# A two-layer graph network: another order for the early windows' work, and for the transfers between the layers

### Which function is being tuned?

```python
h = relu(layernorm(x))
support = h @ W0
x = x + segment_sum(support[src] * edge_weight[:, None], dst)      # first layer

h = relu(layernorm(x))
h1 = h @ W1.T + b
deg = 1 + number of edges with this dst
norm = deg[row] ** -0.5 * deg[col] ** -0.5                         # edges and self-loops
x = x + segment_sum(norm[:, None] * h1[col], row)                  # second layer
```

### What was edited?

It has four parts. On the sync engine the counts of a quad are stored right after its sums, ahead of the weight stores and row loads. On VectorE `support_share` (moments of later rows), the chunk one-hots, the own selection, `later_windows` and `scale_shift` stand ahead of `further`, the next quad's first one-hots and the second part of the quad, which moves into the next turn. On ScalarE the square root `std` stands ahead of the counts and the eviction of the quad. Between the layers all five transposing loads stand ahead of the store of tile 18 and of the loads of x1, and the store and the load of the degrees are issued by GpSimd, behind its last work, and no longer by the sync engine.

```diff
--- before.py
+++ after.py
@@ -503,9 +503,6 @@
                 sp.wait_ge(win_lo, n + 1)
                 for z in range(2):
                     sp.dma_start(a_dram[z, n], parked[:, z]).then_inc(a_out, 16)
-
-            def park_counts(n):
-
                 sp.wait_ge(c_lo, n + 1)
                 for z in range(2):
                     sp.dma_start(c_rows[z][:, :, n * RQ:(n + 1) * RQ], c_parts[:, z]).then_inc(c_out[0], 16)
@@ -542,12 +539,9 @@
                     sp.wait_ge(own_ready, len(OWN_AT))
                     sp.wait_ge(table_ready, 2)
                     fetch_parked(0)
-                if w > 0:
-                    park_counts(w - 1)
             sp.wait_ge(sup_out, T)
             sp.dma_start(xt[:, 0, :], x[0:P, :]).then_inc(xt_in[0], 16)
             park_quad(PQ - 1)
-            park_counts(PQ - 1)
             fetch_parked(1)
             for k in range(2):
                 sp.wait_ge(w_out[k], 16 * KD)
@@ -614,24 +608,17 @@
                 for z in range(2):
                     load_w1(f, z)
             sp.wait_ge(agg_ready, T - 1)
-            store_x1(last, 0)
-            sp.wait_ge(deg_ready, 1)
-            sp.dma_start(deg_dram.rearrange("t p -> p t"), deg[:, 0:T], allow_slow_non_contiguous=True).then_inc(deg_out, 16)
             sp.wait_ge(win_lo, NQ)
             sp.wait_ge(c_out[0], 32 * (PQ + T - PRE))
             sp.wait_ge(c_out[1], 32 * (T - PRE))
-            load_first_parts(0, 0)
+            for j in range(HJ):
+                load_first_parts(0, j)
+            store_x1(last, 0)
             for s in range(2):
                 sp.wait_ge(x1_out[s], 16 * last)
             for k in range(4):
                 sp.wait_ge(sup_free, k + 1)
                 load_x1(k)
-                load_first_parts(0, k + 1)
-                if k == 0:
-                    sp.wait_ge(deg_out, 16)
-                    flat = deg_dram.rearrange("t p -> (t p)")
-                    sp.dma_start(deg[0:RW, T:2 * T], flat[0:N].rearrange("(t p) -> p t", p=RW),
-                                 allow_slow_non_contiguous=True).then_inc(degu_in, 16)
             sp.wait_ge(agg_ready, T)
             sp.wait_ge(x1_out[0], 16 * (T // 2))
             load_x1(4)
@@ -853,6 +840,13 @@
                              of=PRE_STEPS if q == QPT - 2 else None)
                 counts_of(QPT * td + q, td, q)
             last_left(NQ - 1, QPT - 1)
+            pool.wait_ge(deg_ready, 1)
+            pool.dma_start(deg_dram.rearrange("t p -> p t"), deg[:, 0:T], allow_slow_non_contiguous=True).then_inc(deg_out, 16)
+            pool.wait_ge(deg_out, 16)
+            flat = deg_dram.rearrange("t p -> (t p)")
+            pool.dma_start(deg[0:RW, T:2 * T], flat[0:N].rearrange("(t p) -> p t", p=RW),
+                           allow_slow_non_contiguous=True).then_inc(degu_in, 16)
+
         @block.vector
         def _(dve):
             steps = [0]
@@ -1234,18 +1228,17 @@
             powers(bank[1][:, 0:1], 0, 1)
             nc.vector.tensor_scalar(scale_of[:, 0:1], sc[:, 8:9], 2.0 ** 13, None, ALU.mult).then_inc(w_pow, 1)
             for w in range(PQ):
-                hots_of(w, 1, 2) if w > 0 else None
+                if w > 0:
+                    hots_of(w, 0, 1)
+                    early_second_part(w - 1)
+                    hots_of(w, 1, 2)
                 sup_left(w + STEP0 - 1)
                 hots_of(w, 2, 8)
                 for g in W1_AT.get(w + STEP0, ()):
                     split_left(g)
+                support_share(w)
                 if w + STEP0 == HOTS_AT:
                     chunk_one_hots()
-                further(w, 2)
-                if w + 1 < PQ:
-                    hots_of(w + 1, 0, 1)
-                early_second_part(w)
-                support_share(w)
                 if w + STEP0 in OWN_AT:
                     own_select(w + STEP0)
                 if w + STEP0 == SELECT_AT:
@@ -1254,6 +1247,8 @@
                     later_windows()
                 if w in MOMENTS_AT:
                     scale_shift(MOMENTS_AT[w])
+                further(w, 2)
+            early_second_part(PQ - 1)
             own_hots(PRE_STEPS, 0, PRE_STEPS - 1, 2)
             for t in range(PQ + STEP0 - 1, T):
                 sup_left(t)
@@ -1567,11 +1562,11 @@
                     tables_out(t)
                 w = t - STEP0
                 if 0 <= w < PQ:
+                    if w in MOMENTS_AT:
+                        std(MOMENTS_AT[w])
                     if w > 0:
                         early_counts_first(w - 1)
                     early_window_out(w)
-                    if w in MOMENTS_AT:
-                        std(MOMENTS_AT[w])
             sup_first(T - 1)
             early_counts_first(PQ - 1)
 
```

### What does the profiler show before the change?

The page is one execution under the profiler, slowest core; times in us unless marked ns, Lnnn a source line. Parts: engine busy times, 40 slices in busy tenths (PEclk is TensorE's granted clock), DMA queues, the critical chain, the costliest instruction groups (busy, mean ns, idle before and its releaser), DMA issues.

```text
span 1489.1 us, 23949 instructions
## 1 busy us (share of the span) xinstructions
PE 1424.4 (96%) x7586; PEld 846.5 (57%) x7587; DVE 899.7 (60%) x1804; ACT 507.8 (34%) x922; POOL 453.1 (30%) x865
## 2 busy tenths in 40 slices
PE   3989999999999999999999997989999999999999
PEld 2445455456666666666676664446446446446455
DVE  7788785653777776677767662873552452542542
ACT  7545555522444445455455541610000000000000
POOL 2247565432555555555555550000000000000000
PEclk9999999999999999999999998999999999999999
DMA  8303443251544535454545558937308008017002
GB/s 308 114 20 60 105 89 36 28 83 49 97 79 71 96 72 104 86 96 80 109 75 92 100 95 139 264 91 155 98 9 217 29 19 206 29 33 193 29 2 83
DMA packets 427818, 139.14 MB, mean 93 GB/s; under 512 B 397705, under 2 KB 409993, under 8 KB 427669
## 3 DMA queue, kind: packets, MB, share of 16 engines
q1 hardware_dynamic: 427669, 137.43, 42.0%
HBM read 53.46 MB, written 53.52 MB: 72 GB/s over the span
## 4 chain that ended last, share of the span: by engine, by line
PE 67%; issue 12%; DVE 6%; SPq 5%; POOL 4%; DMA 2%; POOLq 2%; ACT 1%; ACTq 0%; DVEq 0%
PE pair L1801 24%; PE pair L1888 18%; PE pair L1948 14%; PE pair L1688 6%; PE pair L1700 4%; SPq L587 3%; DVE own_w L1365 1%; POOLq L766 1%; DMA h<-in_L_gnn_W 1%; SPq L592 1%; POOL deg_acc L787 1%; POOL fbuf L769 1%; POOL fbuf L771 1%; DMA x_scratch<-xt 1%; POOL fbuf L780 1%
## 5 line engine op out<-in xcount | busy, mean ns | idle before, releaser
L1801 PE MATMUL pair<-h,area 128*128 128x512 f16 x2400 | 542.7, 379 | 0.0
L1801 PEld LDWEIGHTS pair<-h,area 128*128 128x128 f16 x2400 | 342.9, 147 | 147.3
L1888 PE MATMUL pair<-area,h 128*128 128x500 f16 x1600 | 340.7, 376 | 9.6 <-DVE h L1302 9.4
L1888 PEld LDWEIGHTS pair<-area,h 128*128 128x128 f16 x1600 | 157.0, 98 | 192.5 <-issue 13.6
L787 POOL TENSOR_TENSOR deg_acc<-deg_acc,area 128x320 f32<-128x320 f32 x160 | 139.7, 873 | 276.0 <-DVE area L1124 274.5
L1948 PE MATMUL pair<-wmat,area 128*125 128x512 f16 x960 | 211.5, 382 | 4.5 <-DVE area L1345 4.5
L1418 ACT ACTIVATE area<-pair 128x320 f32<-128x320 f32 x160 | 70.1, 438 | 329.8 <-PE pair L1700 327.6
L1622 ACT ACTIVATE area<-pair,sc 128x500 f16<-128x500 f32 x40 | 27.1, 677 | 450.0 <-PE pair L1888 450.0
L1948 PEld LDWEIGHTS pair<-wmat,area 128*125 128x125 f16 x960 | 131.7, 138 | 81.7 <-issue 7.3
L792 POOL TENSOR_TENSOR aux<-area,aux 128x320 f16<-128x320 f32 x144 | 147.6, 1025 | 0.0
L1700 PE MATMUL pair<-slots 128*128 128x120 f16 (+1 forms) x1152 | 112.5, 235 | 20.4 <-DVE slots L1061 18.0
(11 more groups left out here) (208 smaller groups left out, 1263.4 us busy)
## 6 DMA issues: line engine op xcount, KB each, us to landing
c_scratch<-aux SPq DMA_DIRECT2D x72, 320.0 KB, 4.5
xt<-in_x SPq DMA_DIRECT2D x19, 512.0 KB, 3.6
x_scratch<-xt SPq DMA_DIRECT2D x19, 512.0 KB, 4.7
xt<-x_scratch SPq DMA_DIRECT2D x20, 448.0 KB
out_x<-xt SPq DMA_DIRECT2D x19, 448.0 KB
h<-x_scratch SPq DMA_DIRECT2D x4, 2048.0 KB, 10.3
h<-in_x SPq DMA_DIRECT2D x5, 1024.0 KB, 6.2
h<-in_L_gnn_W SPq DMA_DIRECT2D x4, 1024.0 KB, 11.4
```

What stands on the lines that cost most here:

```text
L1801: last = pe.matmul(sum_pair(e)[:, half * H:(half + 1) * H], wts(e)[:, q, :, k], hpart(k, r)[:, half * H:(half + 1) * H], start=k == q == r ...
L1888: ins = pe.matmul(sums_of(c, f), hpart(k, q)[:, f * P:(f + 1) * P], counts, start=first and q == 0, stop=last and q == 1, skip_group_check ...
```

### How fast was the old version?

| | before |
|---|---|
| median of 3 runs | 1490.42 us (1487.72 to 1490.92) |
| the profiled execution: time, span | 1490.92 us, 1489.1 us |
| granted clock of TensorE, mean | 0.989 |
| PE busy | 1424.4 us (96%) |
| DVE busy | 899.7 us (60%) |
| ACT busy | 507.8 us (34%) |
| POOL busy | 453.1 us (30%) |
| PE busy in 100 to 200, 200 to 300 us | 92.09, 94.22 us |
| PE busy in 900 to 1000 us | 87.25 us |

### What was expected?

TensorE was taken to bound nearly all of the span, so only its idle places could gain. From 1490.4 us, 4 us (early windows) and 3.5 us (between layers: 2 - 4.5 - 1) came off: about 1483 us, range 1471 to 1498.

### Faster or slower?

Run time went up by 0.94%.

| | before | after |
|---|---|---|
| median (range) | 1490.67 us (1487.72 to 1492.35), 4 runs | 1502.62 us (1501.31 to 1504.87), 4 runs |
| ratio after to before | | 1.0094, 95% interval 1.0076 to 1.0113 |
| profiled execution: time, span | 1490.92, 1489.1 us | 1509.67, 1507.9 us |
| granted clock, mean | 0.989 | 0.984 |
| PE busy | 1424.4 us | 1422.7 us |

The kernel is slower, by about 12 us. The profiled execution after lies 7 us above the median, so its trace shows the loss rather too large. TensorE is as busy as before; what is new is idle time. The starts of the products are those of the timeline; the 327.55 us given above for the first dense product comes from the chain of work that ended last, and the timeline has it at 327.39 us.

What follows compares the result with a forecast made beforehand.

Steps and rivals of the forecast that it cites:

- The change takes this store off the queue: Between the layers: the 10 KB degree store no longer blocks the x1 load; first rows estimated 2 us later, behind five transposes.
- strongest rival: Between the layers: degree store still slows transposes on shared engines, first rows some 15 us later, about 1498 us; slower given 0.25.
- The 2 us: Between the layers: estimated delay of the first x1 rows, and PE with them, from five transposes and a row store ahead.
- The term of the first stage: Early windows: work moved into VectorE's 25.6 us wait was to save 4 us of PE's 13.3 us idle time.
- sends the counts out before the weight stores: Early windows: part of the change named in the forecast of the first stage, with no cost of its own given.
- VectorE's wait for the eviction: Early windows: 25.6 us before line 1124, into which moments, own_select and later_windows were to be put.
- ScalarE's 16.3 us of waits for the scales: Early windows, before line 1458: claimed to shrink from 16.3 us because the moments no longer follow the eviction.
- A term that came out by luck: Second layer: earlier transposes and bias let VectorE's norms end before PE, removing 4.52 us wait; about 1 us low clock saved.

### Why was the prediction wrong?

The forecast was 1483 us, 7.5 us faster; the kernel took 1502.62 us, 12 us slower (ratio 1.0094, 1.0076 to 1.0113).

**The main cause.** The store and the load of the degrees, some 10 KB each in elements of 4 bytes, run on GpSimd's queue beside the transposing DMAs and the loads, and slow them. With only these two transfers moved to GpSimd's queue the kernel took 1500.72 us against 1489.51 us, as much as with the whole rearrangement between the layers (1500.83 us). With that rearrangement in place and the degrees moved as 80-byte rows it took 1478.03 us: the five transposes were then issued in 12.22 us instead of 31.75 us, and TensorE waited 5.63 us for the second layer instead of 24.88 us. In the changed kernel's own trace the transposes took 36.41 us and TensorE waited 30.74 us, against 9.44 us before.

**The step that failed: "The change takes this store off the queue", so the first rows of x1, the first layer's result, land 2 us later.** The store left the sync engine's queue, and slowed the transposes from the other one. I had read its 20.1 us to landing as a blocked queue, and put the five transposes at the 12.99 us of a stretch where nothing slow was in flight. In the changed kernel the first rows came 25.65 us later, 4.4 us of it from the first stage; TensorE's wait grew by 21.3 us where the sum had 2 us. The Trainium skill (DMA: Bandwidth & Descriptors, "Issuing engines are not separate DMA queues") says that DMAs of the sync, scalar and GpSimd engines run on the same 16 DMA engines and interleave. The trace agrees: 36.41 us for the transposes beside the degrees. The prediction named this course as its strongest rival, that the degree store still slows the transposes, and gave it 15 us and 1498 us (15 us in place of 2 us in its own sum makes 1496 us); it was still too small.

**The 2 us were too few even without a slow transfer.** With the degrees as 80-byte rows, the first rows of x1 reached ScalarE at 920.11 us in the new order, behind all five transposes, and at 909.73 us in the old one, behind one transpose, in traces whose first layers end 0.3 us apart (the degrees go by GpSimd's queue in the first and by the sync engine's in the second). The medians were 1478.03 us (0.9909 of the kernel before, 0.9880 to 0.9938) and 1475.20 us (0.9882, 0.9860 to 0.9903), so no gain of the new order shows.

**Why the second queue is worse than the first.** Before, the same two transfers were in flight too, in one queue with the others, and they were not free: as 80-byte rows on that queue the kernel took 1475.20 us against 1491.84 us. On a queue of their own they cost 11 us more. What is seen is that the first three transposes then took 42.6 us to issue and not 32.7 us, and that the degrees' load was issued 8.5 us earlier, as soon as the store had landed. Whether the second queue or the earlier moment does it is not settled by these runs. The Trainium skill (DMA: Bandwidth & Descriptors, "Queues, rings and completion order") states that each DMA engine takes turns between queues, a whole packet at a time; that would fit, but no run here shows the turns.

**The term of the first stage: 4 us gained; measured about 5 us lost.** This stage builds the sums and counts of the first 16 quads. Its three parts of the change alone took 1494.19 us against 1489.51 us. The step that failed is that the prediction put no price on the part that "sends the counts out before the weight stores". The counts wait for GpSimd's remainder, so each weight store behind them goes out later, and ScalarE, in program order, waits for it before it writes the next weight block: 38.2 us of waits in the changed kernel, none before. With only this order of the sync engine changed, the kernel took 1497.53 us against 1491.84 us, and TensorE waited 19.2 us in this stage instead of 13.5 us; ScalarE's new waits there were 18.2 us for the weight stores and 11.5 us for the stores of the sums. That the order costs this is shown; the way from ScalarE's waits to TensorE's is argued. VectorE's wait for the eviction did fall, from 25.6 to 11.9 us, as I had said; new waits of 17.8 us (weight blocks) and 16.7 us (own selection) took its place. ScalarE's 16.3 us of waits for the scales were to shrink and were 17.3 us.

**A term that came out by luck.** The wait of 4.52 us ahead of the first product with the weights went, and 192 of these products took 41.8 us instead of 44.3 us; the sum had these at 4.5 and 1 us. The reason given was that the transposes and the bias would land earlier. VectorE started its norms, which stand behind the bias, 9.86 us later than before; the wait went because TensorE came to these products still later, having started the second layer 25.65 us later. In the old order with the degrees as 80-byte rows the wait was gone as well, and there VectorE did start earlier, at 962.29 us instead of 978.25 us. In these runs the earlier bias came with the form, and not with the new order.

### What carries over to other kernels?

Look at a DMA's landing time beside its bytes before you move it: 10 KB that needs 20 us may be slow by its form, and moving it to another engine's queue may only change whom it slows. Try the form first: rows instead of elements took the store from about 20 us to 4.4 us and the kernel down by 17 us. These rows left the second layer's degrees wrong, so the 17 us are what a right layout without the element-wise transfers could gain, and no run here has one. And when the order of one in-order queue is changed, follow each transfer that now stands behind a new wait to the engine that waits for its completion.

### What was not expected of the hardware?

- Element-wise transfers of 10 KB on GpSimd's queue made five transposing DMAs take 31.75 to 36.41 us to issue, against 12.22 us beside the same bytes in rows. They cost more on a second queue (1500.72 us) than in line with the others (1489.51 us).
- With only the form changed, the store of the degrees on GpSimd's queue landed after 19.9 us in elements of 4 bytes and after 3.4 us in rows of 80 bytes. The 19.9 us were measured beside the transposes; what it takes alone is not shown. The Trainium skill (DMA: Bandwidth & Descriptors, "Rules for kernel authors") says that a last dimension that is not contiguous becomes one descriptor for each element; the software queue's packets over the two transfers, 208 in elements and 64 in rows, point the same way.
